# Output bias back in the matmul, the affine shift back in the block, and the layer-norm steps one slot earlier

**Profiler page.** How to read it: one execution, slowest core, us unless ns; L and a number is a source line. 1 busy time by engine, 2 the same in 40 slices (tenths; PEclk the granted TensorE clock), 3 DMA queues, 4 the chain that set the end, 5 groups by cost and what they waited for, 6 DMA issues and landing times. The chain is left out here.

```text
span 1880.8 us, 33517 instructions
## 1 busy us (share of the span) xinstructions
PE 1373.7 (73%) x12580; PEld 777.1 (41%) x12580; DVE 1312.5 (70%) x2324; ACT 1005.6 (53%) x1837; POOL 777.9 (41%) x812
## 2 busy tenths in 40 slices
PE   6997349987389438777872973445589699789898
PEld 4543125665334125555551421001245354445566
DVE  4698899932667545676766635999999999987200
ACT  1675335422244137677772434334498799786454
POOL 2354000000623024344322102666688779778433
PEclk9998669998589758898885885556699899889899
DMA  6596000000135266786622236798665475452000
GB/s 247 185 373 241 15 0 1 1 1 3 43 137 177 68 152 103 137 135 126 104 56 77 71 91 174 169 226 223 154 150 132 94 190 140 107 126 54 1 12 12
DMA packets 152100, 211.84 MB, mean 113 GB/s; under 512 B 107039, under 2 KB 112095, under 8 KB 138880
## 3 DMA queue, kind: packets, MB, share of 16 engines
q1 hardware_dynamic: 151940, 209.70, 43.1%
HBM read 154.85 MB, written 31.75 MB: 99 GB/s over the span
## 5 line engine op out<-in xcount | busy, mean ns | idle before, releaser
L2640 POOL TENSOR_TENSOR mf_st<-mf_st,mf_c_rep 128x1024 f32<-128x1024 f32 x128 | 301.2, 2353 | 235.6 <-DVE mf_st L2708 235.6
L2708 DVE TENSOR_TENSOR_SCAN mf_st<-mf_dA,mf_u_ps 128x512 f32<-128x512 f32 x256 | 310.4, 1213 | 0.0
L2543 PE MATMUL mf_y_ps<-mf_st,c_consts 128*32 128x512 f32 x512 | 141.1, 775 | 151.4 <-POOL mf_st L2640 105.4
L2584 PE MATMUL mf_eh<-mf_parts,mf_w 128*128 128x512 f16 x768 | 197.5, 395 | 28.2 <-POOL mf_parts L2659 19.0
L2819 ACT ACTIVATE mf_dA<-c_dt,c_neg_a 128x496 f32<-128x496 f32 x256 | 166.2, 700 | 95.4 <-DVE mf_st L2708 94.5
L2604 PE MATMUL mf_ey<-mf_w,mf_hid 128*128 128x256 f16 x1536 | 196.6, 280 | 0.0
L2702 DVE TENSOR_TENSOR mf_u_ps<-mf_st,mf_b_ps 128x512 f32<-128x512 f32 x256 | 177.7, 694 | 18.4 <-DMA mf_st<-xs 7.6
L2663 POOL TENSOR_TENSOR mf_hid<-mf_g,mf_hid 128x512 f16<-128x512 f32 x128 | 148.6, 1162 | 97.9 <-ACT mf_g L2836 97.9
L2604 PEld LDWEIGHTS mf_ey<-mf_w,mf_hid 128*128 128x128 f16 x1536 | 154.1, 101 | 51.6 <-issue 4.8
L2833 ACT ACTIVATE mf_hid<-mf_eh,c_vecs 128x512 f16<-128x512 f32 x128 | 88.0, 688 | 128.7 <-PE mf_eh L2584 128.2
L1243 POOL TENSOR_SCALAR mg_we<-mg_we 128x2048 f32<-128x2048 f32 x2 | 10.8, 5382 | 299.7 <-DMA mg_we<-in_l_we 299.7
(11 more groups left out here) (476 smaller groups left out, 2797.3 us busy)
## 6 DMA issues: line engine op xcount, KB each, us to landing
mf_st<-xs SPq DMA_DIRECT2D x64, 1024.0 KB, 7.3
a_ctx_t<-in_ctx_t SPq DMA_DIRECT2D x16, 1024.0 KB, 9.3
a_ctx_n<-in_ctx_n SPq DMA_DIRECT2D x16, 1024.0 KB, 7.9
cqs<-a_whole_rows SPq DMA_DIRECT2D x16, 512.0 KB, 6.8
mo_raw<-in_l_w SPq DMA_DIRECT2D x16, 512.0 KB, 3.7
ws<-mo_split SPq DMA_DIRECT2D x32, 256.0 KB, 2.3
t_cq<-cqs SPq DMA_DIRECT2D x16, 512.0 KB, 4.5
mf_w<-ws SPq DMA_DIRECT2D x32, 256.0 KB, 9.3
```

The costliest lines, as they stand in the source:

```text
L2543: m = e.matmul(y_ps[T * j:T * j + T, :], c.pick[:, gg, :], st[u % RING][:, j, :], start=(gg == 0), stop=(gg == 3))
L2584: m = e.matmul(bank("hidden", n)[:, :], w1[q][w][:, j, f * P:(f + 1) * P], parts[b % 2][x][:, j, :], start=(j == 0 and w + x == 0), stop=( ...
L2640: e.tensor_tensor(half(u, h), half(u, h), over(c_rep[u // UNITS % 2][:, :], [P, 2, BT], 1), ALU.mult).then_inc(hcs("done"), 1)
L2708: e.tensor_tensor_scan(st[u % RING][:, j, :], dA[:, n % AHEAD, :], u_ps[j % 2][:, :], 0.0, ALU.mult, ALU.add).then_inc(hs("done"), 1)
```

**Starting point.**

| what | before |
|---|---|
| median of three runs, us | 1881.06 |
| profiled execution, us | 1882.62 |
| span in the profile, us | 1880.8 |
| busy, us: TensorE / VectorE / ScalarE / GpSimd | 1373.7 / 1312.5 / 1005.6 / 777.9 |
| scan L2708, 256 of them, ns each | 1213 |
| product ahead of a scan L2702, 256 of them, ns each | 694 |
| product of two states with C on GpSimd L2640, 128 of them, ns each | 2353 |
| VectorE busy of the 153 us from 1444 to 1597 us | 142.27 |
| TensorE busy of the same stretch, us | 128.3 |

**Reference program.**

```python
# L1_attn: x is the layer-normed input
residual = x
xz = x @ in_proj_w.T + in_proj_b            # then conv, silu, x_proj, delta
h = dA * h + dBx                            # scan over 32 steps, 512 channels x 16 states
y = jnp.einsum('bdn,bn->bd', h, C_t) + D * x_t
y = y * jax.nn.silu(z)
y = y @ out_proj_w.T + out_proj_b
r = y + residual
return (r - mu) * lax.rsqrt(var + LN_EPS) * ln_gamma + ln_beta

# outside
x = x + L1_attn(layernorm(x))
x = x + L1_ffn(layernorm(x))                # logits, softmax gate, gelu(x w1 + b1) w2 + b2 for each expert
```

**Change tried.** The output bias is added by a matmul of one row of ones with the bias row, as the last pass of each out-projection group; the residual is stored without it. The beta is added by GpSimd in the post phase, between the gain and the add into X. The residual add, both roots, both normalisations, the transposes, the features, the logits and the gate steps stand one slot or part of a slot earlier, and the transposes come behind both hidden steps of their slot and no longer between them. The ring of the PSUM banks follows that order. Before, TURN is 4.

```diff
--- before.py
+++ after.py
@@ -2154,7 +2154,6 @@
         acc = [sb(f"acc{u}", [P, BT]) for u in range(2)]
         ssm = [sb(f"ssm{u}", [NR, BT]) for u in range(2)]
 
-        res = sb("res", [P, TILES, C])
         lg, na, ez, wz, lz, dz, mz, step = (sb(f"dt_{k}", [P, TILES]) for k in
                                             ("lg", "na", "ez", "wz", "lz", "dz", "mz", "step"))
         loaded, xn_out, z_out, made = sem("loaded"), sem("xn_out"), sem("z_out"), sem("made")
@@ -2168,16 +2167,16 @@
                                              (("xs", DC), ("silus", DC), ("zs", DC), ("rows_kept", 1), ("lg_kept", 1)))
         x_t, z_t, rows_t, lg_t = (Steps(sem(k), [("done", m)]) for k, m in
                                   (("x_t", DC), ("z_t", DC), ("rows_t", 1), ("lg_t", 1)))
-        spread, resid, shifted = sem("spread"), done(sem, "resid"), done(sem, "shifted")
+        spread = sem("spread")
         block = ctx.enter_context(nc.Block())
 
         @block.sync
         def _(e):
             e.dma_start(w_in[:, :, :], c.d["l1_w_in"]).then_inc(loaded, 16)
             e.dma_start(w_x[:, :, :], c.d["l1_w_x"]).then_inc(loaded, 16)
+            e.wait_ge(*N.at("norm", 0))
             for i in range(BLOCKS):
-                e.wait_ge(*resid.at("done", i))
-                e.dma_start(c.d["xns"][i], res[:, i * KT_:(i + 1) * KT_, :]).then_inc(xn_out, 16)
+                e.dma_start(c.d["xns"][i], n.xn[:, i * KT_:(i + 1) * KT_, :]).then_inc(xn_out, 16)
             for i in range(BLOCKS):
                 at = slice(i * BT, (i + 1) * BT)
                 e.wait_ge(*silus.at("done", i))
@@ -2192,18 +2191,6 @@
             e.wait_ge(x_out, 4 * BLOCKS * 16)
             for u in range(2):
                 e.wait_ge(ssm_out[u], BLOCKS // 2 * 16)
-
-        @block.gpsimd
-        def _(e):
-            resid.start(e)
-            shifted.start(e)
-            for i in range(BLOCKS):
-                at = slice(i * KT_, (i + 1) * KT_)
-                e.wait_ge(*N.at("norm", 0, i * KT_ + KT_ - 1))
-                e.tensor_tensor(res[:, at, :], n.xn[:, at, :], over(c.row["out_b"], [P, KT_, C], 1), ALU.add).then_inc(resid("done"), 1)
-            for i in range(BLOCKS):
-                at = slice(i * KT_, (i + 1) * KT_)
-                e.tensor_tensor(c.X[:, at, :], c.X[:, at, :], over(c.row["m_beta"], [P, KT_, C], 1), ALU.add).then_inc(shifted("done"), 1)
 
         @block.tensor
         def _(e):
@@ -2429,7 +2416,6 @@
         N = BLOCKS * UNITS
         SLOTS = FIRST + DELAY + BLOCKS * UNITS + 2
         products = ((0, 0), (0, 1), (1, 0))
-        TURN = DELAY - 1
 
         def place(u):
             i, k = divmod(u, UNITS)
@@ -2448,11 +2434,10 @@
         ring = []
         for s in range(SLOTS):
             b, p = post(s)
-            ring += [("hidden", n) for n in hiddens(s)[:1]]
-            ring += [("turn", 2 * b + k) for k in range(2) if p == TURN]
-            ring += [("hidden", n) for n in hiddens(s)[1:]]
+            ring += [("hidden", n) for n in hiddens(s)]
             ring += [("out", 2 * b + k) for k in range(2) if p == 0]
-            ring += [("logits", b)] if p == TURN + 1 else []
+            ring += [("turn", 2 * b + k) for k in range(2) if p == 3]
+            ring += [("logits", b)] if p == 4 else []
         order = {step: k for k, step in enumerate(ring)}
 
         def freed(kind, n):
@@ -2552,7 +2537,8 @@
                 for k in (2 * kk, 2 * kk + 1):
                     out = bank("out", 2 * b + kk)[:, (k % 2) * C:(k % 2 + 1) * C]
                     for q in range(DC):
-                        m = e.matmul(out, gz[:, q, k * P:(k + 1) * P], w_out[:, q, :], start=(q == 0), stop=(q == DC - 1))
+                        e.matmul(out, gz[:, q, k * P:(k + 1) * P], w_out[:, q, :], start=(q == 0), stop=False)
+                    m = e.matmul(out, c.ones[0:1, 0:P], c.row["out_b"][0:1, :], start=False, stop=True)
                 m.then_inc(outs("done"), 1)
 
             def turn(b, j):
@@ -2616,9 +2602,6 @@
                         combine(n - LAG)
                 if 1 <= s <= N:
                     sums(s - 1)
-                if p == TURN:
-                    turn(b, 0)
-                    turn(b, 1)
                 for n in steps[1:]:
                     hidden(n)
                     if n >= LAG:
@@ -2626,7 +2609,10 @@
                 if p == 0:
                     project(b, 0)
                     project(b, 1)
-                if p == TURN + 1:
+                if p == 3:
+                    turn(b, 0)
+                    turn(b, 1)
+                if p == 4:
                     logits(b)
             for n in range(BLOCKS * HIDDEN - LAG, BLOCKS * HIDDEN):
                 combine(n)
@@ -2649,6 +2635,10 @@
             def gain(b):
                 e.wait_ge(*my_normed.at("done", b * KT_ + KT_ - 1))
                 e.tensor_tensor(r[:, :, :], r[:, :, :], over(c.row["m_gamma"], [P, KT_, C], 1), ALU.mult).then_inc(*pown())
+
+            def shift(b):
+                e.wait_ge(*pown.now())
+                e.tensor_tensor(r[:, :, :], r[:, :, :], over(c.row["m_beta"], [P, KT_, C], 1), ALU.add).then_inc(*pown())
 
             def add(b):
                 e.wait_ge(*pown.now())
@@ -2669,7 +2659,7 @@
                 steps = hiddens(s)
                 if s < N:
                     weigh(s, 0)
-                if p == 2:
+                if p == 1:
                     gain(b)
                 for n in steps[:1]:
                     low(n)
@@ -2679,11 +2669,13 @@
                     add(b)
                 if s < N:
                     weigh(s, 1)
+                if p == 1:
+                    shift(b)
+                if p == 4:
+                    rest(b, 0)
+                    rest(b, 1)
                 for n in steps[1:]:
                     low(n)
-                if p == TURN:
-                    rest(b, 0)
-                    rest(b, 1)
 
         @block.vector
         def _(e):
@@ -2715,14 +2707,14 @@
                 x = xq[n % 2][:, :]
                 e.scalar_tensor_tensor(x, x, c.vec["D"][:, q:q + 1], y_ps[:, :], ALU.mult, ALU.add).then_inc(skip("done"), 1)
 
-            def residual(b, kk):
+            def residual(b):
                 e.wait_ge(r_in, (b + 1) * 16)
-                e.wait_ge(*outs.at("done", 2 * b + kk))
-                x = r[:, 2 * kk:2 * kk + 2, :]
-                e.tensor_tensor(x, x, bank("out", 2 * b + kk)[:, :].rearrange("p (k f) -> p k f", k=2), ALU.add).then_inc(r1("done"), 1)
-                if kk:
-                    e.wait_ge(*r1.at("done", 2 * b + 1))
-                    moments(e, own, my_var, my, r)
+                for kk in range(2):
+                    e.wait_ge(*outs.at("done", 2 * b + kk))
+                    x = r[:, 2 * kk:2 * kk + 2, :]
+                    e.tensor_tensor(x, x, bank("out", 2 * b + kk)[:, :].rearrange("p (k f) -> p k f", k=2), ALU.add).then_inc(r1("done"), 1)
+                e.wait_ge(*r1.at("done", 2 * b + 1))
+                moments(e, own, my_var, my, r)
 
             def normalised(m, std, normed, b, src):
                 e.wait_ge(*std.at("done", b))
@@ -2789,22 +2781,22 @@
                         scan(s, j)
                     if j == 0 and 0 <= s - 5 < N and (s - 5) % 4 == 0:
                         finish((s - 5) // 4)
-                    if p == 1 and j > 0 and j < 3:
-                        residual(b, j - 1)
-                    if p == 2 and j == 1:
+                    if p == 0 and j == 3:
+                        residual(b)
+                    if p == 1 and j == 1:
                         normalised(my, my_std, my_normed, b, r)
-                    if p == TURN - 1 and j == 1:
+                    if p == 2 and j == 2:
                         e.wait_ge(*affine.at("done", b))
                         moments(e, own, fg_var, fg, c.X[:, rows(b), :])
-                    if p == TURN and j == 0:
+                    if p == 3 and j == 0:
                         normalised(fg, fg_std, fg_normed, b, c.X[:, rows(b), :])
-                    if p == TURN + 2 and j == 0:
+                    if p == 5 and j == 0:
                         gate_squares(b)
                     if p == DELAY + 1 and j == 2 and b > 0:
                         final(b - 1)
-                    if p == TURN + 4 and j == 0:
+                    if p == 7 and j == 0:
                         gate_less(b)
-                    if p == TURN + 6 and j == 2:
+                    if p == 9 and j == 2:
                         gate_norm(b)
             final(BLOCKS - 1)
 
@@ -2847,24 +2839,22 @@
                 b, p = post(s)
                 if s + 1 < N:
                     decays(s + 1)
-                if p == TURN + 5:
+                if p == 8:
                     e.wait_ge(*less.at("done", b))
                     e.activation(sq[:, :, :].rearrange("p k e -> p (k e)"), lg[:, :, :].rearrange("p k e -> p (k e)"), ACT.Exp,
                                  scale=2.0).then_inc(exps("done"), 1)
```

(16 more changed lines are left out.)

**After the run.** Slower: a run takes 0.80% more time than it did.

The changed kernel takes 1892.12 us (median of six runs, 1889.61 to 1898.75), the kernel before 1878.74 us (six runs, 1871.64 to 1882.62). The ratio is 1.0080, with a 95% interval of 1.0056 to 1.0103: slower by 0.8%, about 13 us.

What follows compares the result with a forecast made beforehand. VectorE was taken to set the pace during the last stage's scans. Out-projection wait +19 us, X wait +14, logits -12, tail +1 to 3, stage before about 0: about +23 us, so 1904 us, range 1884 to 1916.

Steps and rivals of the forecast that it cites:

- The case that it held likeliest: Whole kernel: slower by over 1%, chance 0.68.
- the case that it gave 0.26: Whole kernel: time within 1% of the kernel before, chance 0.26.
- The wait for the out-projection: Residual add at the end of slot 0: VectorE meets the projection too early, +19 us over three blocks.
- The bias: Out-projection: the bias adds eight passes, about 1.7 us.
- Block 0: Out-projection in block 0: VectorE stands still about 4 us, not about 8, as TensorE's queue is short.
- The wait for X: VectorE reads X before GpSimd's add ends: 6 us in blocks 1 and 2, 2.4 in block 0, +14 us.
- five tensor operations and three low parts: GpSimd from first normalisation to add into X: gain, shift, add, two state products, low parts of 1.16 us; about 15 us.
- The logits' wait: Gate logits, computed a slot earlier: VectorE's wait goes, some 2.5 us per block stays at the last combine; -12 us.
- The tail: Last block, with no scans to hide behind: bias and shift lie on its chain, +1 to 3 us.
- The step that failed: Scan phase: each place where VectorE meets another engine too early counts; these waits were summed into the +23 us.
- The stage before: Stage before the scans: loses eight GpSimd adds off its path, about 0.

**Why the prediction was right in direction, and where its sum went wrong.**

The prediction was 1904 us (1884 to 1916), 23 us slower; measured was 1892.1 us, 13.4 us slower, inside the range. The case that it held likeliest, slower by over 1% (0.68), did not come; the change is 0.8% slower (0.6 to 1.0%), in the case that it gave 0.26. That the sum came within 10 us is in part luck: its misses have opposite signs.

**The main cause.** The work that moved into the post phase, the output bias as eight one-row matmul passes per block and the beta as one GpSimd add per block, is what makes the kernel slower. It stands where other engines wait for it. With both left out of the changed kernel it took 0.9971 of the kernel before; with both, 1.0080: 20 us (12 to 29 by the intervals of the two ratios). At the old slots the same work cost 17 us (from 0.9968 to 1.0058), so the cost is not one of the new slots. The bias passes make each out-projection 10.0 us instead of 6.9 us long, 12.4 us over four blocks, and the beta add puts 2.35 us of GpSimd ahead of each add into X, 9.4 us over four. That is 21.8 us of work, and most of it is on the path: VectorE waits at both places (27.0 and 15.9 us, against 18.3 and 11.0 us without that work), the scan phase is 586.6 us long, 574.9 without, and the last block has nothing beside it (its tail is 158.1 us long, 151.5 without; part of this difference goes with the granted clock, 0.96 and 0.98). With only the bias passes left out the ratio was 1.0002, with only the beta add left out 1.0027. Against it stands the gain of the stage before, which lost eight GpSimd adds: 6 us by a run that only leaves them out. In ratios, step by step, the adds left out are -0.0032, the slots +0.0003 and the moved work +0.0109; by construction these add up to the 0.0080 measured.

**The wait for the out-projection.** The step said that VectorE meets the projection too early at the end of slot 0 and loses 19 us more there than before. The mechanism was right and the size too small: 27.0 us against 1.3 before, 25.7 more. Two terms were mis-sized by about as much. The bias was put at 1.7 us a block and was 3.1 us: a pass of one row takes 0.31 us, more than the 0.22 us of a full one, and each group behind one takes 0.19 us longer; leaving the passes out took 8.7 us off the wait of three blocks, against 5.1 by the prediction's figure. Block 0 was put at 4 us, half of the others, and waits 7.9 us (blocks 1 and 2: 10.1 and 9.0).

**The wait for X.** Counted as 6, 6 and 2.4 us from five tensor operations and three low parts; measured 6.05, 6.05 and 3.80 us, 15.9 us in all. The count of what stands in GpSimd's queue was right; block 0 is 1.4 us over it.

**The logits' wait.** It was said to go, with 5 us kept at the last combine of the block before: -12 us. It went from 17.1 to 0.8 us with 4.1 us at the combine: -12.2 us. Right.

**The tail.** +1 to 3 us; the profiles show +1.9 us. This hides two terms: in the new slots without the moved work the tail is shorter, 151.5 us, and with that work 6.6 us longer. Neither is exact, as the clock differs: the same tail as before, at the old slots, took 156.2 us at a granted clock of 0.96 and 152.8 us at 0.97.

**The step that failed: the sum takes each us of waiting as a us of time.** The waits grew by 29.4 us, the scan phase by 16.4. VectorE's busy time fell by 12.3 us for the same 666 instructions, since many tiny operations that ran beside GpSimd and ended only with its operation (2.40 us for 128x4 elements) now run when GpSimd is idle (0.17 us); three lines of moments are 9.3 us of it. The new slots with bias and beta added as before show it without any moved work: 15.4 us more idle, 11.6 us less busy, and a time of 1.0008 of before (0.9982 to 1.0034). With the moved work at the old slots VectorE was busy for 539.4 us, as before (539.2), so what is given back comes with the slots. The prediction's terms hold some 14 us for the pieces of work (5 for the bias, 7 for the beta add, 2 in the tail) and the other 9 us for the slots, as new waits less the logits' wait. The slots cost nothing that can be measured; the work cost 20 us.

**The stage before.** "Eight GpSimd adds off its path: about 0" was wrong, and is the second step that failed. VectorE waited for none of them, but VectorE's sixteen normalising operations took 11.4 us beside them, and 5.3 us without. With nothing but these adds left out the kernel took 0.9968 of before, 6 us less.

The two misses (about 12 and 6 us back) are larger than those the other way (some 7 us at the projection, 1.5 us at X), and so the prediction's change was 10 us too large.

**What to carry to other kernels.**

Before work is put into a chain between two engines, look at whether the far engine stands still at the end of it, or would with the longer chain. Here the same pieces of work cost 17 us where VectorE had waited there for only 1.3 us, and 20 us where it waited for 29 us, however short the operation and however idle the engine that did it. A wait of the pacing engine need not be all loss: compare the busy time of the same instructions in both kernels, not only the waits. And an add on an otherwise idle GpSimd was not free here where VectorE had normalising operations or small ones with two inputs beside it: compare the max with the median of such operations (2447 with 404 ns) to see it.

**What was not expected of the hardware.**

**A matmul pass of one row.** The weight loads of the out-projection in the changed kernel, bias row (L2541) and a full group (L2540), min/median/max ns:

```profile
L2541 PEld LDWEIGHTS mf_eh<-c_rows,c_ones x32: 181/182/184, 1282.4 to 1752.0; 1*128 1x128 f32 x32
...
L2540 PEld LDWEIGHTS mf_eh<-mf_w_out,mf_gz x128: 186/190/338, 1279.1 to 1751.4; 128*128 128x128 f32 x128
```

Loading one row took 182 ns, loading 128 rows 190. The Trainium skill, page "TensorE: Matmul & The Clock Gate", section "LDWEIGHTS (loading the stationary operand)", says that the number of columns sets the time and not the contraction depth; the trace agrees. That the pair of passes then takes 0.62 us in the chain, and the next eight 1.92 instead of 1.73 us, was not expected; why, was not tried.

**Tiny operations held by GpSimd.** In the kernel before, a VectorE operation on 128x4 elements took 2.40 us beside a GpSimd product of 2.36 us, and 0.17 us when GpSimd was idle. Over the scan phase VectorE's busy time for the same instructions differs by about 12 us, most of it such cases.

**The clock of a fixed stretch.** The stretch from the normalisation to the first scan had a granted clock between 0.78 and 0.86 in eight single executions, and with the same code without adds it took from 124.6 us (0.86) to 127.6 us (0.82). So a difference of a few us between two single profiles of it is no evidence for the change.
